# Two-pass decoder: sums inverted per four pairs, soft experts reordered, loads and reloads rearranged

## The edit

- Attention: four pairs put their sums into rows of one bank (a sliding window of `ones_of` picks the rows); one reciprocal serves four pairs, four matmuls with `heads_of` spread it over the channels, and one multiply of 128x512 scales them. The unscaled output of a pair goes to banks[7] and is copied out by ScalarE; on TensorE the transposes and value matmuls come ahead of the values' projection.
- Soft experts: column logits are computed for 128 slots x 512 tokens at a time, five blocks ahead, and scaled before they are turned, not by the scale of the GELU. Turned dispatch weights have two buffers. The order of the steps on TensorE, ScalarE and VectorE changes.
- Loads: the weights come in three parts, those of the preparation first; x and layer weights come ahead of the rest. The preparation's order on VectorE follows.
- The second pass begins with the second half, whose x is copied on chip to a spare buffer and whose residual stays; the first half is reloaded into the spare buffer during the pass. The context is reloaded earlier.

```diff
+PREPARED = [("ident", P), ("pad_reset", CHP), ("mask", SEQ), ("x0_q", P), ("x0_k", P), ("f_w1", HID)]
...
-            sp.dma_start(wts[:, :], w_dram).then_inc(wts_loaded, 16)
-
+            sp.dma_start(wts[:, 0:PREPARED_COLS], w_dram[:, 0:PREPARED_COLS]).then_inc(prep_loaded, 16)
...
             for i in range(HALVES):
...
+                if i == 0:
+                    sp.dma_start(wts[:, PREPARED_COLS:CENTERED_COLS],
+                                 w_dram[:, PREPARED_COLS:CENTERED_COLS]).then_inc(centers_loaded, 16)
                 for k in range(2):
+                    for g in (2 * k, 2 * k + 1):
+                        sp.dma_start(xin_(g), xT[:, i * HTOK + g * CH:i * HTOK + (g + 1) * CH]).then_inc(x_loaded[g], 16)
                     sp.dma_start(lwt[k][:, :], lw_dram[:, k * LCOLS:(k + 1) * LCOLS]).then_inc(lw_loaded[k], 16)
+                if i == 0:
+                    sp.dma_start(wts[:, CENTERED_COLS:], w_dram[:, CENTERED_COLS:]).then_inc(wts_loaded, 16)
                 sp.dma_start(cx[:, :], ctxT[:, i * HTOK:(i + 1) * HTOK]).then_inc(ctx_loaded, 16)
                 for k in range(2):
...
-            sp.wait_ge(y_kept, HALVES * G)
+                if i == 0:
+                    for g in range(G):
+                        sp.wait_ge(x_ready, ev(i, "n2", g))
+                        sp.dma_start(keep_dram[:, g * CH:(g + 1) * CH], xin_(g)).then_inc(spilled, 16)
+                    for g in range(G):
+                        sp.wait_ge(x_ready, ev(i, "conv", g))
+                        sp.dma_start(res_dram[:, g * CH:(g + 1) * CH], x_(g)).then_inc(spilled, 16)
+                    sp.wait_ge(spilled, 2 * G * 16)
+            last = HALVES - 1
+            sp.wait_ge(x_ready, ev(last, "n2", G - 1))
+            sp.dma_start(cx[:, :], ctxT[:, last * HTOK:]).then_inc(ctx_loaded, 16)
+            for g in range(G):
+                sp.wait_ge(x_ready, ev(last, "conv", g))
+                sp.dma_start(spare_(g), x_(g)).then_inc(x_freed[g], 16)
+                sp.sem_inc(x_reloaded[g], 16)
+                sp.sem_inc(kept_reloaded[g], 16)
             for i in range(HALVES):
-                for g in range(G):
-                    sp.dma_start(x_(g), res_dram[:, i * HTOK + g * CH:i * HTOK + (g + 1) * CH]).then_inc(x_reloaded[g], 16)
-                for g in range(G):
-                    sp.dma_start(xin_(g), keep_dram[:, i * HTOK + g * CH:i * HTOK + (g + 1) * CH]).then_inc(kept_reloaded[g], 16)
-                sp.dma_start(cx[:, :], ctxT[:, i * HTOK:(i + 1) * HTOK]).then_inc(ctx_loaded, 16)
+                if i < last:
+                    for g in range(G):
+                        sp.wait_ge(x_ready, ev(i, "mlp", g))
+                        sp.dma_start(xin_(g), keep_dram[:, g * CH:(g + 1) * CH]).then_inc(kept_reloaded[g], 16)
+                    sp.wait_ge(x_ready, ev(i, "attn1", G - 1))
+                    for g in range(G):
+                        sp.dma_start(spare_(g), res_dram[:, g * CH:(g + 1) * CH]).then_inc(x_reloaded[g], 16)
+                    sp.dma_start(cx[:, :], ctxT[:, 0:HTOK]).then_inc(ctx_loaded, 16)
                 for g in range(G):
                     sp.wait_ge(x_ready, ev(i, "n5", g))
-                    sp.dma_start(outT[:, i * HTOK + g * CH:i * HTOK + (g + 1) * CH], x_(g)).then_inc(stored, 16)
-                sp.wait_ge(stored, i * (G * 16) + G * 16)
+                    at = (last - i) * HTOK + g * CH
+                    sp.dma_start(outT[:, at:at + CH], x_(g)).then_inc(x_freed[g], 16)
+            for g in range(G):
+                sp.wait_ge(x_freed[g], 16 * (HALVES + 1))
...
+                    if r % G == 0 and r >= G:
+                        pe.wait_ge(den_inv, chunk_at(i, a, r // G - 1))
                     for e in range(2):
                         for quad in range(4):
                             j = 2 * quad + e
-                            m = nc.tensor.matmul(banks[6][VB * quad:VB * quad + VB, P:2 * P], W("ones_of")[:, VB * e:VB * e + VB],
-                                                 pt_(r)[:, P * j:P * j + P], start=(e == 0), stop=(e == 1),
-                                                 tile_position=(0, VB * quad))
+                            at = 14 - (r % G * 2 + e) * 2
+                            m = nc.tensor.matmul(banks[6][VB * quad:VB * quad + VB, 0:P], W("ones_of")[:, at:at + VB],
+                                                 pt_(r)[:, P * j:P * j + P], start=(e == 0 and r % G == 0),
+                                                 stop=(e == 1 and r % G == G - 1), tile_position=(0, VB * quad))
                     m.then_inc(pv_done, 1)
+                if p >= G + 3 and (p - 3) % G == 0:
+                    pe.wait_ge(pt_copied, att(i, a, p - 2))
+                    spread_inverses(i, a, (p - 3) // G - 1)
+            pe.wait_ge(den_inv, chunk_at(i, a, G - 1))
+            spread_inverses(i, a, G - 1)
...
+        def spread_inverses(i, a, g):
+            for k in range(G):
+                m = nc.tensor.matmul(banks[5][:, P * k:P * k + P], W("heads_of")[:, P * k:P * k + P], rden_(g),
+                                     start=True, stop=True)
+            m.then_inc(inv_spread, 1)
...
+                    act.wait_ge(pv_done, att(i, a, r))
+                    nc.scalar.activation(ot_(g)[:, t:t + P], banks[7][:, 2 * P:3 * P], ACT.Copy).then_inc(ot_copied, 1)
...
+        def invert_sums(dve, i, a, g):
+            dve.wait_ge(pv_done, att(i, a, G * g + G - 1))
+            nc.vector.reciprocal(rden_(g), banks[6][:, 0:P]).then_inc(den_inv, 1)
+
+        def scale_outputs(dve, i, a, g):
+            dve.wait_ge(inv_spread, chunk_at(i, a, g))
+            dve.wait_ge(ot_copied, att(i, a, G * g + G - 1))
+            nc.vector.tensor_tensor(ot_(g), ot_(g), banks[5][:, :], ALU.mult).then_inc(ot_done, 1)
...
-                if 0 <= p - 3 < PAIRS:
-                    r = p - 3
-                    g, t = pair_tokens(r)
-                    dve.wait_ge(pv_done, att(i, a, r))
-                    nc.vector.reciprocal(rden_(r), banks[6][:, P:2 * P]).then_inc(den_inv, 1)
-                    dve.wait_ge(den_inv, att(i, a, r))
-                    nc.vector.tensor_tensor(ot_(g)[:, t:t + P], banks[6][:, 0:P], rden_(r), ALU.mult).then_inc(ot_done, 1)
+                if p >= G + 2 and (p - 2) % G == 0:
+                    invert_sums(dve, i, a, (p - 2) // G - 1)
+                if p >= G + 3 and (p - 3) % G == 0:
+                    scale_outputs(dve, i, a, (p - 3) // G - 1)
+            scale_outputs(dve, i, a, G - 1)
...
         def soft_tensor(pe, i):
-            def logits(p):
+            def rows(p):
                 xn, lo = xn_(xn_hi, p), xn_(xn_lo, p)
-                pe.wait_ge(xn_split, i * (2 * PAIRS) + (2 * p + 2))
+                pe.wait_ge(xn_split, i * (2 * G) + (2 * (p // G) + 2))
                 if p >= 1:
...
                 product(banks[1][:, :], xn, se_hi[:, :], lo, se_lo[:, :]).then_inc(f_logits, 1)
-                if p >= 1:
-                    pe.wait_ge(ed_arg, fp(i, p - 1))
-                if p >= 2:
-                    pe.wait_ge(edt_split, fp(i, p - 2))
-                for c in range(SC):
-                    chunk = slice(P * c, P * c + P)
-                    m = product(banks[2][:, chunk], se_hi[:, chunk], xn, se_lo[:, chunk], lo)
-                m.then_inc(f_logitsT, 1)
                 if p >= 1:
...
                 product(banks[0][:, :], xn, fw_hi[:, :], lo, fw_lo[:, :]).then_inc(f_up, 1)
 
+            def columns(n):
+                q, chunk = n // SC, slice(P * (n % SC), P * (n % SC) + P)
+                pe.wait_ge(xn_split, i * (2 * G) + (2 * q + 2))
+                if n >= 4:
+                    pe.wait_ge(ed_arg, fp(i, 0 if n == 4 else n - 1))
+                if n >= AHEAD:
+                    pe.wait_ge(edt_split, fp(i, n - AHEAD))
+                product(columns_bank(n)[:, :], se_hi[:, chunk], xn_group(xn_hi, q), se_lo[:, chunk],
+                        xn_group(xn_lo, q)).then_inc(f_logitsT, 1)
...
-            logits(0)
-            logits(1)
+            for n in range(SC):
+                columns(n)
+            rows(0)
+            rows(1)
+            columns(SC)
             turn_dispatch(0)
             turn_combine(0)
             for p in range(PAIRS + 1):
...
                     if p < PAIRS:
                         up(p, 2 * c)
                         up(p, 2 * c + 1)
+                    if c == 0 and p + 1 < PAIRS:
+                        turn_combine(p + 1)
+                    if c == 1 and p + AHEAD < PAIRS:
+                        columns(p + AHEAD)
                     if c == 2 and p >= 1:
+                        turn_sum(p - 1)
+                    if c == 2 and p + 1 < PAIRS:
+                        turn_dispatch(p + 1)
+                    if c == 3 and p >= 1:
                         down(p - 1)
-                    if c == SC - 1 and p + 2 < PAIRS:
-                        logits(p + 2)
```

(184 more changed lines are left out.)

190 lines of the change are left out of this document (71 added, 119 removed).

## The program it belongs to

```python
# layer 0: x = LN(x + rwkv(x)); x = LN(x + xattn0(x, ctx)); x = LN(x + soft_moe(x))
# layer 1: x = LN(x + ssm_mlp(x)); x = LN(x + xattn1(x, ctx)); x = LN(x + routed_moe(x))
# both attentions: 16 heads of 8, 64 queries x 64 keys per sequence
attn = softmax(q @ k.T / sqrt(8)); x = (attn @ v) @ wo
# soft experts: 512 slots (8 experts x 64)
logits   = rms(x) @ rms(slots).T             # 64 x 512 per sequence
dispatch = softmax(logits, axis=tokens)
combine  = softmax(logits, axis=slots)
h   = gelu((dispatch.T @ rms(x)) @ w1)       # 512 x 512 per sequence
out = combine @ (h @ w2)
```

## Baseline

| | before |
|---|---|
| median of 3 (lowest to highest) | 1984.71 us (1984.61 to 1986.05) |
| profiled execution, span | 1984.26 us, 1982.3 us |
| PE, DVE, ACT, POOL busy | 1646.0, 1276.9, 1156.8, 160.4 us |
| first half through layer 0 and the state-space part | to 798 us; the second half to 1580 us |
| first attention, 385 to 470 us | DVE busy 73.50, PE 65.85 us |
| second attention, 1640 to 1705 us | DVE busy 61.41, PE 55.00 us |
| soft experts, 515 to 735 us | PE busy 217.18, ACT 158.61 us |
| first 22 us | DMA share 0.83; first centering matmul at 22.10 us |
| between the halves of the second pass (chain) | store of outT 3.73 us, then reload of x 3.15 us |

### Profiler output for the unedited kernel

How to read it: one execution, slowest core, us unless ns; L and a number is a source line. 1 busy time by engine, 2 the same in 40 slices (tenths; PEclk the granted TensorE clock), 3 DMA queues, 4 the chain that set the end, 5 groups by cost and what they waited for, 6 DMA issues and landing times.

```text
span 1982.3 us, 26440 instructions
## 1 busy us (share of the span) xinstructions
PE 1646.0 (83%) x9224; PEld 784.3 (40%) x9224; DVE 1276.9 (64%) x2071; ACT 1156.8 (58%) x1930; POOL 160.4 (8%) x116
## 2 busy tenths in 40 slices
PE   3888887787999997588888787699998788787878
PEld 1333333254555542233333234455553235433443
DVE  5898885596444436699898469534443649634963
ACT  3777766355677765367677535567776346434543
POOL 0000000362000000000000056000000002000200
PEclk9999998899899998799999889889999799999999
DMA  3000000000000003000000000000000110001000
GB/s 144 0 18 0 18 1 0 0 2 2 1 1 1 1 5 115 1 1 18 17 1 1 0 1 2 1 1 1 1 1 22 46 40 2 1 26 60 2 1 21
DMA packets 9201, 28.68 MB, mean 14 GB/s; under 512 B 1008, under 2 KB 1136, under 8 KB 8432
## 3 DMA queue, kind: packets, MB, share of 16 engines
q1 hardware_dynamic: 9072, 26.97, 3.7%
HBM read 20.67 MB, written 6.29 MB: 14 GB/s over the span
## 4 chain that ended last, share of the span: by engine, by line
PE 50%; DVE 23%; issue 12%; ACT 10%; POOL 3%; DMA 1%; DVEq 0%; ACTq 0%; POOLq 0%; SPq 0%
PE banks_upper L1008 7%; PE banks_upper L283 6%; PE banks_lower L278 5%; DVE b_m L498 4%; PE banks_upper L884 3%; PE banks_upper L377 2%; DVE b_de L842 2%; PE banks_lower L1024 2%; DVE b_mx L543 2%; PE banks_lower L884 2%; ACT b_rs L293 2%; PE banks_upper L886 2%; PE banks_lower L1349 2%; PE banks_upper L885 2%; ACT b_rs L296 2%
## 5 line engine op out<-in xcount | busy, mean ns | idle before, releaser
L377 PE MATMUL banks_lower<-b_m,layer_weights 128*128 128x512 f32 x448 | 228.3, 641 | 66.1 <-DVE b_m L498 63.3
L278 PE MATMUL banks_lower<-x,wts 128*128 128x512 f32 x288 | 163.5, 696 | 75.9 <-DVE x L589 26.8
L1078 ACT ACTIVATE b_vs<-banks_upper,b_de 128x512 f32<-128x512 f32 x256 | 159.1, 685 | 85.3 <-PE banks_upper L886 85.3
L288 ACT ACTIVATE b_sq<-banks_lower 128x512 f32<-128x512 f32 x144 | 83.3, 595 | 193.8 <-PE banks_lower L278 193.7
L283 PE MATMUL banks_upper<-b_sq,wts 128*128 128x512 f32 x288 | 148.3, 639 | 25.2 <-ACT b_sq L288 25.2
L377 PEld LDWEIGHTS banks_lower<-b_m,layer_weights 128*128 128x128 f32 x448 | 85.7, 199 | 194.8 <-DVE b_m L498 104.8
L1008 PE MATMUL banks_upper<-b_vs,b_m 128*64 128x512 f32 x512 | 142.3, 632 | 0.0
L293 ACT ACTIVATE b_rs<-banks_upper,wts 128x512 f32<-128x512 f32 x144 | 99.0, 687 | 51.8 <-PE banks_upper L283 51.8
L278 PEld LDWEIGHTS banks_lower<-x,wts 128*128 128x128 f32 x288 | 57.1, 215 | 168.0 <-DVE x L589 41.5
L498 DVE SCALAR_TENSOR_TENSOR b_m<-b_sq,layer_weights,b_hp 128x512 f32<-128x512 f32 x160 | 109.9, 744 | 0.0
L283 PEld LDWEIGHTS banks_upper<-b_sq,wts 128*128 128x128 f32 x288 | 50.2, 202 | 122.6 <-ACT b_sq L288 109.4
(11 more groups left out here) (273 smaller groups left out, 3633.7 us busy)
## 6 DMA issues: line engine op xcount, KB each, us to landing
layer_weights<-layer_w SPq DMA_DIRECT2D x8, 836.5 KB, 6.1
context<-ctxT SPq DMA_DIRECT2D x4, 1024.0 KB, 10.0
wts<-w SPq DMA_DIRECT2D x1, 2933.5 KB, 9.7
x_in<-xT SPq DMA_DIRECT2D x8, 256.0 KB, 7.3
kept<-x_in SPq DMA_DIRECT2D x8, 256.0 KB, 2.3
residual<-x SPq DMA_DIRECT2D x8, 256.0 KB, 2.2
x<-residual SPq DMA_DIRECT2D x8, 256.0 KB, 3.6
x_in<-kept SPq DMA_DIRECT2D x8, 256.0 KB, 6.2
```

The source lines that it names most:

```text
L278: nc.tensor.matmul(A(g), W("center"), x_(g), start=True, stop=True).then_inc(centered, 1)
L288: nc.scalar.activation(flat("sq", g), A(g), ACT.Square).then_inc(squared, 1)
L377: return nc.tensor.matmul(out, lwt[l % 2][:, LW[name]:LW[name] + P], rhs, start=start, stop=stop)
L1078: nc.scalar.activation(h_(n), banks[4 + n % 3][:, :], ACT.Gelu, scale=stat("dinv", p)[:, k:k + 1]).then_inc(gelu_done, 1)
```

## On the chip

Change in run time: -3.3%.

The changed kernel takes 1920.57 us (median of 4, 1916.64 to 1921.65) against 1985.38 us in the same runs: ratio 0.9665, 95% interval 0.9643 to 0.9686, 64.8 us less. 1913 us was forecast, range 1880 to 1952. The profiled execution took 1916.64 us, its span is 1914.7 us, 67.6 us less than before.

What follows compares the result with a forecast made beforehand. VectorE was taken to bound the first attention, with TensorE next, and TensorE the soft experts. Terms of 32 + 18 + 24 - 18 + 6 + 10 = 72 us saved gave 1913 us, range 1880 to 1952.

Steps and rivals of the forecast that it cites:

- Attention, VectorE sets the pace: Both attentions: fewer reciprocals and wider multiplies on VectorE, until TensorE takes over, gain 8 us in each of four, 32 us.
- Wide column logits: Soft experts, TensorE: three wide matmuls for twelve narrow ones save about 0.55 us per pair, 18 us over 32 pairs.
- New order of the soft experts: Soft experts: last sums of a pair run during ScalarE's next softmaxes, saving 0.75 us per pair, 24 us.
- Longer start of the soft experts: Soft experts: VectorE handles four column blocks before the first expert matmul, about 9 us more per half, 18 us lost.
- Loads: Kernel start: a third of the weights, not all 2.9 MB, should land first, 6 us sooner.
- Ends of the second pass: Two ends of the second pass: reloads of about 3.6 us, one behind a store, leave the path, 10 us.
- The way to a slower kernel: Soft experts: TensorE and ScalarE wait for each other, 64 us; TensorE gives attentions nothing back; about 2033 us; chance 0.05.

## Looking back

### Why the prediction was right, and where its terms missed

The kernel fell from 1985.4 to 1920.6 us; 1913 us were forecast, within a range of 1880 to 1952. The main cause is that the engine that set the pace in two stages has less to do, or waits less, per pair of sequences. In the soft experts TensorE computes the column logits in three wide matmuls per pair and not in twelve narrow ones (24.4 us in this stage when the narrow ones were put back), and it no longer waits for the first GELU of a pair (15.2 us when the work that fills this wait was moved away). In the attentions VectorE inverts the sums once per four pairs (23.0 us when idle reciprocals were put back). Net of its longer start, the stage of the soft experts gave 28.6 us of the 67.6 that the profiles differ by; the attentions gave 22.9. That the sum came within 7 us is in part luck: the attentions gave 9 us less than forecast, the soft experts, the loads and the ends of the second pass more.

- **Attention, VectorE sets the pace: right in the first, too large in the second.** Twelve reciprocals of 0.95 us per attention were to give 8 us in each of four, 32 us; 8.0, 8.1, 3.9 and 3.0 us came. With twelve idle reciprocals put back in each, the two halves of the first attention took 19.4 us more, above the 16.0 that they had won, so there the reciprocals are the cause; those of the second took 3.6 us more, about half of the 6.9 won, and the rest of that gain was not taken apart. The failed step is that both attentions were given one size. The second had 4.31 us per pair before, not 4.98, and TensorE, which takes over at 4.06 us (3.79, and 1.09 per four pairs for the new spreading matmuls), leaves 0.25 us per pair to win. That TensorE would take over was forecast.
- **Wide column logits: right, mis-sized a little.** 0.55 us per pair was forecast; with the narrow ones put back a pair took 0.61 us more and the kernel 23.1 us more, where 18 us had been counted. Narrow matmuls start 0.11 us apart. The Trainium skill, "TensorE: Matmul & The Clock Gate", section "LDWEIGHTS (loading the stationary operand)", gives the columns over 1.2 in nanoseconds for a weight load, by estimate 0.107 us for 128. The spacing in the trace agrees; that the weight load is what sets it was not tested apart. Three loads for 512 tokens replace twelve.
- **New order of the soft experts: size about right, the reason given was not the one.** 0.75 us per pair was forecast from the last sums filling the time of ScalarE's softmaxes. A pair went from 14.32 to 12.86 us in three of four, 1.46; without the 0.61 of the wide columns, 0.85 is left. With the last sums alone put back nothing was lost (1916.4 us), so this step failed, and that 0.75 is near 0.85 is luck. With the turning of the combine weights put behind the four ups as well, 0.41 us per pair were lost: work between the first two ups and the next two, for which the turning alone is enough, is what keeps TensorE from waiting for the first GELU. The other 0.44 us were not taken apart. In the trace, one of three groups of turns takes 0.44 us and not 0.59, and a GELU without a scale per partition 0.60 us and not 0.69; the second buffer of the dispatch weights was not tried alone.
- **Longer start of the soft experts: right.** 9 us per half was forecast, 10.85 us measured, and the chain stays on VectorE's work on the column blocks for 11.6 us, as was said.
- **Loads: right.** 6 us; the loads alone were worth 6.0 us at the first centering matmul (7.3 us of kernel time with them put back), the order of the preparation 1.9 more.
- **Ends of the second pass: about right in sum, one part not foreseen.** 10 us were forecast. In the traces 7.2 us came between its halves, where the store and reload left the path, and 4.2 at its start: 0.8 in the stretch that held the reload and 3.4 in the MLP behind it. These 3.4 us go with the clock. TensorE had stood idle for 5.26 us until the reload was in, and for 2.31 us after the change; over the next 22 us the granted clock was 0.84 before and 1.00 after, four centering matmuls took 3.78 and 2.08 us, eight matmuls of the MLP 5.40 and 3.70. No run put the reloads back.
- The way to a slower kernel, TensorE and ScalarE waiting for each other in the new order, did not come: TensorE is busy 168.86 of 170 us and the chain of a pair has no wait.

### To carry to other kernels

Find, for each stage, the engine that fills it and the next one behind it: the gap between the two per step, not the work removed, bounds the gain, and two stages of the same code can differ. A busy TensorE of 99% can still hide waits and single matmuls that could run side by side; the chain of waits in one period shows them. When a ring of three buffers makes a fourth step wait, put other work ahead of the third step, and try the move together with the rest of the order it belongs to, since alone it cost the older kernel 7.9 us in this stage. Compare stage by stage: a total also holds what happened in stages that were not touched.

### What was not expected of the hardware

- VectorE's spreading multiply of 128x512 took 1.39 to 1.42 us in the first attention before, beside a GpSimd busy 40.64 of 60 us, and 0.68 to 0.74 us in the second, where GpSimd was busy 12.54 of 65. In the trace after, where VectorE began first (399.20 us, GpSimd's subtraction 399.36), the multiply took 0.68 us and the subtraction 2.28; where it began during a subtraction (408.12, the other from 407.09), they took 1.43 and 1.90 us. The Trainium skill, "Trainium Architecture — The Big Picture", section "What this means for kernel authors", says that the two engines share a pair of ports under an exclusive lock; the trace agrees. The 0.7 us fit the difference between the two attentions before, 4.98 and 4.31 us per pair, so that by these numbers the first had more to give because of them.
- The same 40 matmul records of the state-space part ran at a granted clock of 0.80 before (26 us), 0.71 after (29 us) and 0.81 with the reciprocals put back (26 us). The code there is the same. With the last sums and the turning both moved, the two state-space stretches took 128.2 us at a mean clock of 0.92, against 136.3 us at 0.85 in the changed kernel. Single differences of a few us between totals therefore say little. What sets the clock there is open.
- A kernel can be slower by more than its period shows: with the turning moved alone the pair grew by 0.26 us and the soft experts by 7.9 us, but the median by 15.3 us, with runs from 1993 to 2008 us. The profiled execution, the slowest of them, took 23.6 us more than that of before, and the other 15.7 us stand in the recurrent layers, whose code is the same, at a granted clock of 0.91 and 0.90 where it had been 0.93 and 0.92. Why the clock was lower there is open.
